# The last stage of a two-layer block kernel: where its batches stand in the drain, and who aggregates their moments

### Which function is being tuned?

```python
B, T, D = 16, 512, 256; H, HD = 16, 16; E, S, HF = 16, 16, 64
q, k = l2norm(heads(norm(x) @ Wq)), l2norm(heads(norm(x) @ Wk)); v = heads(x @ Wv)
gates = (q @ gq)[..., :, None] * (k @ gk)[..., None, :]
x1 = layernorm(x + (sigmoid((q @ k.T - THRESH) * SHARP) * gates @ v) @ Wo + bo)
xn = layernorm(x1) * gamma + beta
logits = l2norm(xn) * scale @ l2norm(mu)            # b n (e s)
dispatch, combine = softmax(logits, over n), softmax(logits, over e and s)
slot_in = dispatch.T @ xn                           # 256 slots for each batch
slot_out = gelu(slot_in @ w1 + b1) @ w2 + b2        # for each expert
out = layernorm(x1 + combine @ slot_out)            # the last stage
```

### Which lines change?

The steps of the last stage move one slot forward and to the front of a slot: step n stands first in slot 65 + n for TensorE and ScalarE (GpSimd keeps it at the end of its slot). VectorE has a slot of its own for the drain, in which the two halves of the residual sums stand between the other steps and the moments near the end. All hidden layers of batches 0 to 12 go to slot 64; the eight of batches 13 to 15 are dealt out in pairs over steps 9 to 12. The scaling of the softmax's reciprocals is done twice for all batches in place of once a batch, and VectorE's aggregation of the moments is replaced by small steps on GpSimd, which work on the even and odd halves that the moments instruction gives. Declarations of tiles and semaphores are left out of the diff below.

```diff
 
         def last_steps(slot_step):
 
-            return range(slot_step(LAST) + 1, B + 3)
+            return range(slot_step(LAST) + 1, B + 2)
+
+        def second_group(n):
+
+            return range(2 * (n - FIRST_GROUP + 4), 2 * (n - FIRST_GROUP + 5)) if FIRST_GROUP - 4 <= n < FIRST_GROUP else ()
 
         def end_step(s):
-            return s - (NCH + 2)
+            return s - (NCH + 1)
...
@@ -484,12 +487,12 @@
                     if s == NCH + 1:
                         load_batch(2)
                         load_batch(3)
-                    if s >= NCH + RING:
-                        load_batch(s - NCH)
+                    if s >= NCH + RING - 1:
+                        load_batch(s - NCH + 1)
 
                 for s in range(FIRST, LAST + 1):
                     slot(None, s)
-                for b in range(LAST - NCH + 1, B):
+                for b in range(LAST - NCH + 2, B):
                     load_batch(b)
...
                 def out_stats(b):
 
-                    pool.wait_ge(oagg, b + 1)
+                    k = b % 2
+                    mean_even, mean_odd = obn[:, k, :, 1], obn[:, k, :, 4]
+                    square_even, square_odd = obn[:, k, :, 2], obn[:, k, :, 5]
+                    pool.wait_ge(obn_ready, TC * (b + 1))
                     if b >= 2:
                         pool.wait_ge(out_ready, TC * (b - 1))
-                    nc.gpsimd.tensor_tensor(orstd[:, b % 2, :], ovar[:, b % 2, :], minus_half[:, 0:TC], ALU.pow).then_inc(ostat_ready, 1)
-                    nc.gpsimd.tensor_scalar(oshift[:, b % 2, 0, :], omv[:, b % 2, :, 0], -1.0, None, ALU.mult).then_inc(ostat_ready, 1)
-                    pool.wait_ge(ostat_ready, 3 * b + 2)
-                    nc.gpsimd.tensor_tensor(oshift[:, b % 2, 1, :], oshift[:, b % 2, 0, :], orstd[:, b % 2, :], ALU.mult)\
+                    nc.gpsimd.tensor_tensor(odif[:, 0, :], mean_even, mean_odd, ALU.subtract).then_inc(opart, 1)
+                    nc.gpsimd.tensor_tensor(osq[:, 0, :], square_even, square_odd, ALU.add).then_inc(opart, 1)
+                    nc.gpsimd.tensor_tensor(osum[:], mean_even, mean_odd, ALU.add).then_inc(opart, 1)
+                    pool.wait_ge(opart, 6 * b + 2)
+                    nc.gpsimd.tensor_tensor(odif[:, 1, :], odif[:, 0, :], odif[:, 0, :], ALU.mult).then_inc(opart, 1)
+                    nc.gpsimd.tensor_scalar(osq[:, 1, :], osq[:, 0, :], 1.0 / D, LN_EPS, ALU.mult, ALU.add).then_inc(opart, 1)
+                    pool.wait_ge(opart, 6 * b + 4)
+                    nc.gpsimd.tensor_scalar(odif[:, 0, :], odif[:, 1, :], 0.25, None, ALU.mult).then_inc(opart, 1)
+                    pool.wait_ge(opart, 6 * b + 6)
+                    nc.gpsimd.tensor_tensor(ovar[:], odif[:, 0, :], osq[:, 1, :], ALU.add).then_inc(ostat_ready, 1)
+                    pool.wait_ge(ostat_ready, 4 * b + 1)
+                    nc.gpsimd.tensor_tensor(orstd[:, k, :], ovar[:], minus_half[:, 0:TC], ALU.pow).then_inc(ostat_ready, 1)
+                    nc.gpsimd.tensor_scalar(oshift[:, k, 0, :], osum[:], -0.5, None, ALU.mult).then_inc(ostat_ready, 1)
+                    pool.wait_ge(ostat_ready, 4 * b + 3)
+                    nc.gpsimd.tensor_tensor(oshift[:, k, 1, :], oshift[:, k, 0, :], orstd[:, k, :], ALU.mult)\
                         .then_inc(ostat_ready, 1)
...
+                    if s == NCH:
+                        for a in range(2):
+                            hidden_gelu(0, a)
+                    if s > NCH:
+                        end_stage(end_step(s))
                     if attn:
...
                     if s == NCH:
-                        for a in range(EP // 2):
+                        for a in range(2, EP):
                             hidden_gelu(0, a)
-                    if s == NCH + 1:
-                        for a in range(EP // 2, EP):
-                            hidden_gelu(0, a)
-                    if s >= NCH:
-                        end_stage(end_step(s))
-                    if s == LAST:
-                        for a in range(EP):
-                            hidden_gelu(1, a)
...
                     for t in range(TC):
@@ -767,6 +781,8 @@
                         slot_out_hi(n)
                     if batch_ok(n - 2):
                         normalise_out(n - 2)
+                    for a in second_group(n):
+                        hidden_gelu(1, a)
...
+                    if s > NCH:
+                        end_stage(end_step(s))
                     if attn:
...
+                    if s == NCH:
+                        for a in range(2):
+                            hidden_layer(0, a)
                     if chunk_ok(s - 6) or chunk_ok(s - 7):
...
                     if s == NCH:
-                        for a in range(EP // 2):
+                        for a in range(2, EP):
                             hidden_layer(0, a)
-                    if s == NCH + 1:
-                        for a in range(EP // 2, EP):
-                            hidden_layer(0, a)
-                    if s >= NCH:
-                        end_stage(end_step(s))
-                    if s == LAST:
-                        for a in range(EP):
-                            hidden_layer(1, a)
...
                     b_from, b_to = groups[g]
@@ -1074,6 +1087,8 @@
                         output_layer(n)
                     if batch_ok(n - 1):
                         combine(n - 1)
+                    for a in second_group(n):
+                        hidden_layer(1, a)
...
+                def drain_slot(s):
+
+                    b, j, n, c = s // TC, s % TC, end_step(s), s - 5
+                    if chunk_ok(c):
+                        for step in range(3):
+                            residual(None, c, step)
+                    if batch_ok(n - 1):
+                        residual_out(n - 1, 0)
+                    if batch_ok(n):
+                        slot_out_lo(n)
+                    if chunk_ok(c):
+                        first_norm(None, c)
+                    if batch_ok(n - 1):
+                        residual_out(n - 1, 1)
+                    if j == 2 and batch_ok(b - 2):
+                        column_max(None, b - 2)
+                    if chunk_ok(c):
+                        second_norm(None, c, 0)
+                    if chunk_ok(s - 6):
+                        scale_logits(None, s - 6)
+                    if chunk_ok(c):
+                        second_norm(None, c, 1)
+                        split_xn(None, c, 0)
+                        second_norm(None, c, 2)
+                        split_xn(None, c, 1)
+                        clamp_xn(None, c)
+                    if j == 3 and batch_ok(b - 2):
+                        normalise_dispatch(None, b - 2)
+                    if batch_ok(n - 1):
+                        out_moments(n - 1)
+                    if j == 0 and batch_ok(b - 3):
+                        split_combine(None, b - 3)
+                        if b - 3 == B - 1:
+                            scale_sums(B - 2, B)
+
                 def slot(i, s):
                     b, j = s // TC, s % TC
 
+                    if s > NCH:
+                        drain_slot(s)
+                        return
...
                     if s == NCH - 1:
                         setup_b2()
-                    if s >= NCH:
-                        end_stage(end_step(s))
+                    if s == NCH:
+                        scale_sums(0, B - 2)
...
-                def residual_out(b):
+                def scale_sums(b_from, b_to):
+                    dve.wait_ge(crec_ready, b_to)
+                    part = crec[:, TC * b_from:TC * b_to]
+                    nc.vector.tensor_scalar(part, part, 1.0 / (W_SCALE * SO_SCALE), None, ALU.mult).then_inc(crec_scaled, 1)
+
+                def residual_out(b, half):
+                    if half == 0:
+                        if b >= 2:
+                            dve.wait_ge(out_ready, TC * (b - 1))
+                        dve.wait_ge(crec_scaled, 1 if b < B - 2 else 2)
+                        dve.wait_ge(xc_loaded[b % RING], 32 * (b // RING + 1))
+                    dve.wait_ge(comb_ready_ps, 2 * b + half + 1)
+                    for t in range(2 * half, 2 * half + 2):
+                        nc.vector.scalar_tensor_tensor(out=y2[:, b % 2, t, :], in0=comb_ps[half][:, t % 2 * D:t % 2 * D + D],
+                                                       scalar=crec[:, TC * b + t:TC * b + t + 1],
+                                                       in1=x1_in(b)[:, t, :], op0=ALU.mult, op1=ALU.add).then_inc(y2_step, 1)
+
+                def out_moments(b):
                     if b >= 2:
-                        dve.wait_ge(out_ready, TC * (b - 1))
-                    nc.vector.tensor_scalar(crec4[:, b % 2, :], crec[:, TC * b:TC * b + TC], 1.0 / (W_SCALE * SO_SCALE), None, ALU.mult)\
-                        .then_inc(crec_copied, 1)
-                    dve.wait_ge(crec_copied, b + 1)
```

(28 more changed lines are left out.)

### What does the profiler show before the change?

How to read it: one execution, slowest core, us unless ns; L and a number is a source line. 1 busy time by engine, 2 the same in 40 slices (tenths; PEclk the granted TensorE clock), 3 DMA queues, 4 the chain that set the end, 5 groups by cost and what they waited for, 6 DMA issues and landing times.

```text
span 1050.6 us, 20270 instructions
## 1 busy us (share of the span) xinstructions
PE 878.6 (84%) x5940; PEld 354.4 (34%) x5940; DVE 794.4 (76%) x2455; ACT 724.6 (69%) x1041; POOL 727.1 (69%) x1083
## 2 busy tenths in 40 slices
PE   4579998898978798888888898988888977877795
PEld 2222333342323233333333233323233322444563
DVE  6766788777778787877797787878787853656866
ACT  0268878767686768585878677777868888534454
POOL 4998899787878687786778687878787733322312
PEclk8589999999999889988999899999999989878988
DMA  4454445464646454554556354646464783746965
GB/s 113 81 100 94 83 111 108 89 130 83 127 110 131 109 108 110 110 129 91 130 110 130 81 134 90 141 85 132 104 127 116 130 144 89 200 125 192 311 194 193
DMA packets 328020, 130.76 MB, mean 124 GB/s; under 512 B 280032, under 2 KB 323840, under 8 KB 327936
## 3 DMA queue, kind: packets, MB, share of 16 engines
q1 hardware_dynamic: 317152, 120.23, 52.0%
q10 hardware_dynamic: 10784, 9.58, 2.9%
HBM read 37.49 MB, written 25.17 MB: 60 GB/s over the span
## 4 chain that ended last, share of the span: by engine, by line
POOL 24%; issue 24%; PE 21%; DVE 13%; ACT 13%; DMA 3%; SPq 1%; POOLq 1%; ACTq 0%; DVEq 0%
POOL rn L504 8%; ACT res L645 7%; PE coll_ps L837 5%; PE f L863 4%; PE score L820 3%; POOL xr L577 3%; PE f L960 2%; POOL rstd L504 2%; DMA xnT<-xn_parts 2%; POOL yrstd L504 2%; POOL xrn L504 2%; PE b L863 2%; PE b L915 1%; ACT res L759 1%; DVE vpad L1486 1%
## 5 line engine op out<-in xcount | busy, mean ns | idle before, releaser
L645 ACT ACTIVATE res<-score 128x1024 f32<-128x1024 f32 x512 | 490.4, 1028 | 137.1 <-PE score L820 136.2
L504 POOL TENSOR_TENSOR rn<-sums,minus_half 128x32 f32<-128x32 f32 x64 | 360.4, 5632 | 31.3 <-DVE sums L1232 31.3
L837 PE MATMUL coll_ps<-res,vpad 128*32 128x512 f32 x2048 | 273.6, 614 | 0.0
L820 PE MATMUL score<-stack 64*128 64x512 f16 x1024 | 179.8, 404 | 72.9 <-ACT res L645 70.2
L820 PEld LDWEIGHTS score<-stack 64*128 64x128 f16 x1024 | 38.5, 94 | 246.8 <-ACT res L645 195.2
L863 PE MATMUL f<-wqk_hi,zT 128*128 128x512 f16 x256 | 91.9, 401 | 0.0
L510 POOL TENSOR_TENSOR yvar<-ymv,ln_eps 128x1 f32<-128x1 f32 x64 | 14.7, 230 | 104.5 <-DVE ymv L1293 103.9
L863 PE MATMUL f<-wv_hi,zT 128*128 128x272 f16 x256 | 68.3, 327 | 17.6 <-DVE v_raw L1212 15.7
L1228 DVE TENSOR_REDUCE sums<-sqg 128x32 f32<-128x512 f32 x64 | 43.6, 681 | 49.6 <-ACT sqg L686 49.4
L837 PEld LDWEIGHTS coll_ps<-res,vpad 128*32 128x32 f32 x2048 | 45.3, 109 | 88.2 <-issue 67.6
L504 POOL TENSOR_TENSOR xrn<-xss,minus_half 128x1 f32<-128x1 f32 x64 | 39.4, 616 | 45.2 <-DVE xss L1322 45.2
(11 more groups left out here) (179 smaller groups left out, 1757.7 us busy)
## 6 DMA issues: line engine op xcount, KB each, us to landing
xs<-in_L_attn_x_dram SPq DMA_DIRECT2D x64, 128.0 KB, 3.0
xr<-in_L_attn_x_dram SPq DMA_DIRECT2D x64, 128.0 KB, 2.3
x_scratch<-x SPq DMA_DIRECT2D x64, 128.0 KB, 2.1
combine_scratch<-combT SPq DMA_DIRECT2D x16, 512.0 KB, 3.5
out_dram<-res ACTq DMA_DIRECT2D x16, 512.0 KB, 4.2
stack<-x_scratch SPq DMA_DIRECT2D x8, 512.0 KB, 4.9
stack<-combine_scratch SPq DMA_DIRECT2D x8, 512.0 KB, 5.5
res<-x_scratch SPq DMA_DIRECT2D x8, 512.0 KB, 5.7
```

What stands on the lines that cost most here:

```text
L504: return nc.gpsimd.tensor_tensor(dst, src, minus_half[:, 0:n], ALU.pow)
L645: nc.scalar.activation(res[:, u, 2 * t:2 * t + 2, :], score_ps[t][:, :, :], ACT.Sigmoid, bias=-THRESH * SHARP, scale=SHARP).then_inc(sig_d ...
L820: last = nc.tensor.matmul(score_ps[t][:, odd, :], stack[rows, b % 2, 1, pair, k * P:(k + 1) * P], stack[rows, b % 2, 0, pair, :], start=Tr ...
L837: last = nc.tensor.matmul(coll_ps[32 * q:32 * q + 32, :], vpad[:, b % 2, k, pair, HD * odd:HD * odd + 2 * HD], res[:, 2 * (w // 2) + q // ...
```

### How long did it take before?

| what | before |
|---|---|
| median of three runs | 1053.62 us |
| the profiled execution: its own time, its span | 1052.65 us, 1050.6 us |
| busy TensorE, VectorE, ScalarE, GpSimd in the span | 84%, 76%, 69%, 69% |
| busy of the same four in 900 to 925 us | 17.77, 15.37, 14.09, 9.12 us of 25 |
| in 985 to 1000 us | 10.65, 9.50, 9.44, 4.32 us of 15 |
| in 1020 to 1050 us | 17.78, 21.74, 14.84, 8.63 us of 30 |
| granted TensorE clock in these three stretches | 0.96, 0.94, 0.87 |

### Faster or slower?

The edit saved 1.2% of the run time.

The changed kernel takes 1040.35 us, the median of four runs (1038.26 to 1042.27), beside 1054.34 us for the kernel before. The ratio is 0.9876 with a 95% interval of 0.9856 to 0.9896, some 13 us less (the two medians alone differ by 14.0). The profiled execution of the changed kernel is the fastest of its four.

What follows compares the result with a forecast made beforehand. The prediction took the drain's chain behind the last slot inputs, where every engine waits for another, as the bound. Some 20 us gained, less 5 (loop and end) and 4 (gelus), made 11 us less: about 1042 us, range 1033 to 1050.

Steps and rivals of the forecast that it cites:

- batch 8's sums near 987 us: In the drain, batch 8's residual sums come near 987 us instead of following the row at 1005.25, some 20 us gained.
- the chunks' own chain: Up to the last slot inputs, the chunks' chain keeps its pace, with batch 9's output layer right behind at about 985.
- the loop of two batches: In the drain, the batches' loop through VectorE, GpSimd and ScalarE grows from 9.26 to about 10.4 us, half a microsecond a batch.
- The seven small steps of GpSimd: Ahead of GpSimd's 1.03 us power, 0.23 us each plus some waits: about 1.8 us more.
- the gelus and their table load: On ScalarE, now inside the drain's loop, the gelu steps and their table load cost 4 us.
- loop and gelus together: In the drain, 4 us of loop growth over seven batches plus 4 us of gelus; one more us at the end.
- The way to a slower kernel: Late GpSimd normalisations and held-back TensorE logits grow each of ten slots by 2 us or more: about 1058; slower chance 0.08.
- That price: Aggregation moved from VectorE to GpSimd lengthens the drain's loop: 4 us over seven batches and one more at the end.

### Why was the prediction right?

The forecast was about 1042 us, 11 us less than before; measured were 1040.35 us, 13 less by the ratio. The main cause of the gain is that less stands behind the last slot inputs. Between their end and batch 8's residual sums (batch 8 is the first whose sums followed the block of the second hidden group before) lay 22.8 us before and lie 3.1 us after, and the slot inputs themselves end 3 us earlier. The 22.8 us were two steps of the last stage (8.6 us), the block of the second hidden group (8.8), and batch 9's output layer with half a combine (5.5), which ran at a granted clock of 0.50 behind the block's idling. With every step one slot later again, all else as changed, the kernel took 1046.07 us, 5 us more than the change; with the second hidden group back in one block it took 1044.30 us, 4 us more. These two make 9 of the 13 us. In the kernel before, dealing out the second hidden group alone took off 3.2 us (ratio 0.997). The step's move from the back to the front of TensorE's and ScalarE's slots was not undone by itself; in the timelines it takes one more step of 4.3 us of TensorE (984.48 to 988.77 before) from behind the slot inputs. Nor was the move of the hidden layers of batches 0 to 12 into one slot. The effects need not add up.

What the prediction did not name is what this rests on: VectorE's new order. With VectorE's steps back at the end of its slot, and all else as changed, the kernel took 1055.32 us and the whole gain was lost. TensorE then stood idle 3 to 5 us ahead of four of the steps, for the low part of the slot outputs that VectorE wrote last in its slot. The last slot inputs ended 13.7 us later, counted from the drain's start (VectorE's first step in slot 64): 7.0 us of it is more idling of TensorE, and 6.7 us is longer matmuls, at a granted clock of 0.87 instead of 0.93. So the new order is a condition of the gain: it lets TensorE have the step in front without holding up the logits behind it. Whether it also gains something by itself is not shown; the new order with TensorE's step left at the end of the slot was not run.

Point by point:

- Forecast: batch 8's sums near 987 us, 20 us earlier. They start at 984.57, 22.8 us earlier. The step was right and a little small, because the chunks' own chain did not only keep its pace, it gained: from the drain's start to the end of the last slot inputs it takes 78.4 us instead of 82.6 (the drain's start itself lies 1.1 us later, 903.05 instead of 901.95). TensorE is idle for 14.0 us of that instead of 19.1, at a granted clock of 0.93 instead of 0.86, and VectorE's sums fill waits for GpSimd. How the 4 us divide between these is not shown.
- Forecast: the loop of two batches goes from 9.26 to 10.4 us. It takes 10.47 us between batches 12 and 14. The seven small steps of GpSimd take 1.59 us, where 1.8 us were forecast. Against the loop before, GpSimd's whole part grew by 1.6 us (3.12 instead of 1.52) and VectorE's aggregation of 0.6 us went. Two small terms that the forecast left out work against each other: 0.18 us less for VectorE's scaling of the reciprocals, and 0.34 us more of waiting for TensorE's combine. So the last tenths of the agreement are luck.
- Forecast: the gelus and their table load cost 4 us, a figure given without a working. From batch 8's sums to batch 12's the changed kernel takes 26.6 us, and two turns of 10.47 would be 20.9, so 5.7 us. TensorE's wait for the last pair, 4.53 us ahead of batch 13's output layer, lies in it; the forecast did not have it.
- Forecast: loop and gelus together 8 us, and one more at the end. Measured are 7.5 and 1.2 us. The split was off: 7.0 of the 7.5 us fall between the sums of batches 8 and 12, where the gelus are (26.6 us instead of 19.6), and only 0.5 between batches 12 and 15, where half a microsecond for each of three batches was forecast.
- The way to a slower kernel that the prediction named, GpSimd late for the chunks' powers and TensorE's logits held back, is a real mechanism, held off by VectorE's order. With the old order VectorE waited 3.06 us for GpSimd's power of a chunk, in the changed kernel 1.67 and 1.57 us, and sums stand behind that wait as other work. With the old order and the aggregation on VectorE the kernel took 1049.01 us, so most of that loss is not GpSimd's and comes with TensorE's wait.

One part of the change costs time: with the aggregation back on VectorE and all else as changed the kernel took 1034.99 us, 5.4 us less than the change. So relieving VectorE is not where the gain comes from. The loop goes through sums, moments, GpSimd and ScalarE in turn, and in it VectorE's aggregation takes about 0.6 us where the small steps take 1.6. That price was forecast, at 5 us with the end; but the profiled executions show only 2.8 us of the 5.4, 1.3 of them ahead of the end of the slot inputs, so that the loop is all of it is not shown.

### What carries over to other kernels?

Find the last result that the drain cannot have earlier, and count what stands behind it in each engine's program; work that does not need it can be moved ahead of it, and the gain is what stood there less what the moved work costs in its new place. Here batch 8 came 22.8 us earlier and 8.7 us of that went back behind it. If one engine's part of a step moves to the front of a slot, move the other engines' parts that it waits for in the next slot as well: here the same step was worth 13 us with VectorE's part early and nothing with it late. In a loop that passes through several engines, look at how long the handed-over work takes on the idle engine, waits between its steps included: here 1.6 us in place of 0.6, and the kernel was 5.4 us faster without the handover.

### What did the runs show of the hardware?

GpSimd's tiny steps (128 x 4 elements) start every 0.15 us when they wait for nothing and every 0.27 to 0.31 us when each waits for the one before, although each is listed with 0.20 us.

A tiny step can be held up by VectorE. The changed kernel's timeline of all engines, around a split of VectorE:

```profile
951.42 0.68 DVE L1366 TENSOR_SCALAR comb_parts<-logit 128x1024 f16<-128x1024 f32 x1
951.58 0.57 POOL L609 TENSOR_TENSOR odif<-obn 128x4 f32<-128x4 f32 x1 [0.76 <-DVE obn L1552]
...
952.13 1.25 DVE L1368 SCALAR_TENSOR_TENSOR comb_parts<-logit,comb_parts 128x1024 f16<-128x1024 f32 x1
952.26 1.18 POOL L611 TENSOR_TENSOR osum<-obn 128x4 f32<-128x4 f32 x1
```

The sum of L611 takes 1.18 us here and 0.20 in the median, and ends at 953.44, with VectorE's instruction at 953.38. The Trainium skill, page "Trainium Architecture — The Big Picture", section "What this means for kernel authors", says that VectorE and GpSimd share a pair of ports under an exclusive lock; these rows agree with it, and no run here took one of the two away to prove it.

TensorE's matmuls can run slower behind its own waits. Before, TensorE waited 4.08 us in the block of the second hidden group (at 997.80); behind the block, in 1001.8 to 1007.4 us, the granted clock was 0.50, which is the lower of its two levels of 1.2 and 2.4 GHz, and the combine's 24 matmuls took 4.66 us. In the changed kernel they take 2.79 us at 982.95, behind 8 us in which TensorE had waited for no more than 0.45 us (at 974.50), and at a granted clock of 1.00 (981.4 to 1001.8 us). The Trainium skill, page "TensorE: Matmul & The Clock Gate", section "What's actually happening", has the clock throttled by default and released by activity; the trace agrees. With VectorE's old order TensorE was busy for 6.7 us more over the slots with nearly the same matmuls (granted clock 0.87 instead of 0.93), nearly as much as the 7.0 us for which it idled more. Not every wait is followed by slower matmuls at once: in the changed kernel the ones behind a wait of 3.03 us, at 940.85, took 0.27 to 0.28 us each, as at 925.12; behind the next wait of 3.29 us, at 944.98, the first took 0.37 us instead of 0.28, and the granted clock of 945 to 950 us was 0.65.
